# One transformer layer on eight cores: loads of the head in pieces of 256 KB in order of use, own rows read as a strided operand of x, and the V units of the first pair done in the head

## The edit

The transfers of the head become 15 pieces of 256 KB (512 columns), each with a semaphore of its own, in the order Wk, first half of x, Wv, second half of x, Wq; two pieces share a slot of the raw buffer, which grows from 4 slots to 5. The tables for the first half of the keys come behind Wv, those of the queries and of the second half behind Wq. The tensor of the own rows is gone: on every core the columns of x are ordered so that its own row is the first of each eight, and the Q units read it as the stationary operand with a stride of 8 columns, in all groups. The tables and the mask follow that order. All four V units of the first pair are computed in the head, in another order of matmuls; the later pairs get two units in each of the groups 0 to 4 and one in the groups 5 and 6. ScalarE, VectorE and GpSimd take the head's work in a new order, and 11 warm-up products replace 16.

```diff
-RAW_SLOTS = 4
-EXTRA_SLOTS = 2
-LATE_SLOT = RAW_SLOTS + EXTRA_SLOTS
-WARM_UP = 16
+RAW_SLOTS = 5
+LATE_SLOT = RAW_SLOTS
+WARM_UP = 11
...
+LATER_V = [(pair, t) for pair in range(1, PAIRS) for t in range(0, NT, 2)]
 def v_units(g):
-    pair, first = (g + 1) // 2, (g + 1) % 2 * 4
-    return [(pair, first), (pair, first + 2)] if g > 0 else [(0, 4), (0, 6)]
+    first = min(2 * g, g + GROUPS - 3)
+    return LATER_V[first:first + (2 if g < GROUPS - 3 else 1)]
...
+HEAD = [("wk", 0)] + [("xt", 0, c) for c in range(NC)] + [("wv", 0, 0), ("wv", 0, 1)] + \
+       [("xt", 1, c) for c in range(NC)] + [("wq", 0, c) for c in range(NC)]
+HALF_ITEM = ITEM // 2
+TABLES_BEHIND = [("wv", 0, 1), ("wq", 0, 3), ("wq", 0, 3)]
 def weight_items():
-    items = [("wk", 0), ("xt", 0, 0), ("xt", 0, 1), ("wv", 0), ("xo", 0), ("wq", 0, 0), ("wq", 0, 1), ("xt", 1, 0),
-             ("xt", 1, 1), ("wk", 1), ("wq", 1, 0), ("wq", 1, 1)]
+    items = HEAD + [("wk", 1), ("wv", 1), ("wq", 1, 0), ("wq", 1, 1)]
...
-        if g % 2 == 0 and g // 2 + 1 < PAIRS:
-            items += [("wv", g // 2 + 1)]
+        if g % 2 == 1 and g // 2 + 2 < PAIRS:
+            items += [("wv", g // 2 + 2)]
...
+POOL_HEAD = {("xt", 1, 1), ("xt", 1, 3), ("wq", 0, 0)}
+DVE_LO = {item for item in HEAD if item not in POOL_HEAD} | {("wo", GROUPS - 1, 1), ("f", 8)} | \
          {("f", n) for n in range(F_EARLY, F_ITEMS) if n % 3}
...
@@ ScalarE, the head @@
-            for item in (("wk", 0), ("xt", 0, 0), ("xt", 0, 1), ("wv", 0), ("xo", 0), ("wq", 0, 0)):
+            for item in [("wk", 0)] + [("xt", 0, c) for c in range(NC)] + [("wv", 0, 0), ("wv", 0, 1)]:
                 weight_hi(item)
             k_turn(0, 0)
+            weight_hi(("xt", 1, 0))
+            weight_hi(("xt", 1, 1))
+            v_hi(0, 0)
+            weight_hi(("xt", 1, 2))
+            k_hi(0, 0)
+            weight_hi(("xt", 1, 3))
+            weight_hi(("wq", 0, 0))
+            v_hi(0, 2)
             weight_hi(("wq", 0, 1))
-            v_hi(0, 0)
-            weight_hi(("xt", 1, 0))
-            k_hi(0, 0)
-            weight_hi(("xt", 1, 1))
-            v_hi(0, 2)
+            weight_hi(("wq", 0, 2))
+            k_turn(0, 1)
+            weight_hi(("wq", 0, 3))
+            k_hi(0, 1)
+            weight_hi(("wk", 1))
+            v_hi(0, 4)
             q_hi(0)
-            k_turn(0, 1)
-            weight_hi(("wk", 1))
-            weight_hi(("wq", 1, 0))
+            v_hi(0, 6)
+            weight_hi(("wv", 1))
...
@@ VectorE, the head @@
             k_times_cos(0, 0)
+            weight_lo(("xt", 1, 0))
             k_sum(0, 0)
             v_lo(0, 0)
+            weight_lo(("xt", 1, 2))
+            k_lo(0, 0)
+            v_lo(0, 2)
+            weight_lo(("wq", 0, 1))
+            weight_lo(("wq", 0, 2))
+            weight_lo(("wq", 0, 3))
+            k_times_cos(0, 1)
             q_rotary(0)
-            weight_lo(("xt", 1, 1))
-            k_lo(0, 0)
-            dve.wait_ge(table_in[1], 48)
+            k_sum(0, 1)
+            v_lo(0, 4)
+            k_lo(0, 1)
+            dve.wait_ge(mask_in, 16)
             nc.vector.tensor_copy(mask[:, T - SPAN:T], mask_raw).then_inc(mask_done, 1)
-            v_lo(0, 2)
             q_lo(0)
-            k_times_cos(0, 1)
+            v_lo(0, 6)
...
@@ TensorE @@
             def q_unit(g):
                 unit = ("q", g, 0)
                 acc = open_bank(unit)
-                if g == 0:
-                    pe.wait_ge(*lo_ready(("xo", 0)))
                 for c in range(NC):
-                    if c % 2 == 0:
-                        pe.wait_ge(*lo_ready(("wq", g, c // 2)))
-                    last = three(acc, cols(xO, c * OWN, OWN), cols(wq, c * REP * HD, REP * HD), c == 0, c == NC - 1)
+                    if g == 0 or c % 2 == 0:
+                        pe.wait_ge(*lo_ready(("wq", g, c if g == 0 else c // 2)))
+                    last = three(acc, [t[:, c * T:(c + 1) * T:CORES] for t in xT], cols(wq, c * REP * HD, REP * HD), c == 0, c == NC - 1)
                 last.then_inc(x_done, 1)
...
             k_unit(0, 0)
             v_unit(0, 0)
-            q_unit(0)
             v_unit(0, 2)
             k_unit(0, 1)
+            q_unit(0)
+            v_unit(0, 4)
             q_turn(0)
+            v_unit(0, 6)
             for g in range(GROUPS - 1):
-                va, vb = v_units(g)
+                *va, vb = v_units(g)
...
                 if g > 0:
                     weighted(g - 1)
-                else:
-                    v_unit(*va)
                 scores(g, 2)
                 scores(g, 3)
                 k_unit(g + 1, 0)
-                if g > 0:
-                    v_unit(*va)
+                for v in va:
+                    v_unit(*v)
                 k_unit(g + 1, 1)
                 q_unit(g + 1)
                 v_unit(*vb)
```

More of the change, by code:

```diff
@@ L74, in pe_units @@
 def pe_units():
-    units = [("k", 0, 0), ("v", 0, 0), ("q", 0, 0), ("v", 0, 2), ("k", 0, 1), ("qt", 0, 0)]
+    units = [("k", 0, 0), ("v", 0, 0), ("v", 0, 2), ("k", 0, 1), ("q", 0, 0), ("v", 0, 4), ("qt", 0, 0), ("v", 0, 6)]
     for g in range(GROUPS - 1):
-        va, vb = v_units(g)
-        units += [("o", g - 1, 0), ("k", g + 1, 0), ("v",) + va] if g > 0 else [("v",) + va, ("k", g + 1, 0)]
+        *va, vb = v_units(g)
+        units += [("o", g - 1, 0)] if g > 0 else []
+        units += [("k", g + 1, 0)] + [("v",) + v for v in va]
         units += [("k", g + 1, 1), ("q", g + 1, 0), ("v",) + vb, ("qt", g + 1, 0), ("r", g, 0)]
@@ L143, in raw_slot @@
         turn = (n - first) % (RAW_SLOTS + 1)
-        return LATE_SLOT if turn == RAW_SLOTS else (first - LATE_SLOT + turn) % RAW_SLOTS
-    return n if n < RAW_SLOTS + EXTRA_SLOTS else (n - RAW_SLOTS - EXTRA_SLOTS) % RAW_SLOTS
+        return LATE_SLOT if turn == RAW_SLOTS else (first - len(HEAD) + turn) % RAW_SLOTS
+    return n // 2 if n < len(HEAD) else (n - len(HEAD)) % RAW_SLOTS
 def last_in_slot(item):
-    before = [i for i in ITEMS[:ITEM_NO[item]] if raw_slot(i) == raw_slot(item)]
-    return before[-1] if before else None
+    before = [i for i in ITEMS[len(HEAD):ITEM_NO[item]] if raw_slot(i) == raw_slot(item)]
+    if before:
+        return before[-1:]
+    return [i for i in HEAD if raw_slot(i) == raw_slot(item)] if raw_slot(item) < RAW_SLOTS else []
 def loads_of_slot(item):
-    return sum(raw_slot(i) == raw_slot(item) for i in ITEMS[:ITEM_NO[item] + 1])
+    return sum(raw_slot(i) == raw_slot(item) for i in ITEMS[len(HEAD):ITEM_NO[item] + 1])
 def f_items(kind, j):
@@ L177, in layer_kernel @@
         xT = [sb(f"xT_{s}", [NC * T], F32R) for s in ("hi", "lo")]
-        xO = [sb(f"xO_{s}", [NC * OWN], F32R) for s in ("hi", "lo")]
         wk = [sb(f"wk_{s}", [NC * HD], F32R) for s in ("hi", "lo")]
@@ L203, in layer_kernel @@
         nxT = [t[:, 0:NC * OWN] for t in Q]
-        actT = [[K[side][:, 0:512], K[side][:, 512:1024], O[side][:, 0:512], xO[side][:, 0:256]] for side in range(2)]
+        actT = [[K[side][:, 0:512], K[side][:, 512:1024], O[side][:, 0:512], wk[side][:, 0:256]] for side in range(2)]
         act, silu = probs[:, 0:INTER], [cosk[:, 0:HALF], cosk[:, HALF:T]]
@@ L221, in item_columns, with head_raw @@
         def item_columns(item):
-            return 512 if item[0] in ("wk", "xo") else ITEM
+            return HALF_ITEM if item[0] == "wk" or item in HEAD else ITEM
+        def head_raw(n):
+            slot, at = n // 2, n % 2 * HALF_ITEM
+            if slot < RAW_SLOTS:
+                return raw[:, slot, at:at + HALF_ITEM]
+            at += (slot - RAW_SLOTS) * ITEM
+            return probs[:, at:at + HALF_ITEM]
         def item_raw(item):
+            if item in HEAD:
+                return head_raw(HEAD.index(item))
             slot = raw_slot(item)
@@ L241, in item_place @@
             if kind == "xt":
-                return xT[side][:].rearrange("p (c t) -> p c t", c=NC)[:, 2 * item[2]:2 * item[2] + 2,
-                                                                       n * HALF:(n + 1) * HALF]
+                at = item[2] * T + n * HALF
+                return xT[side][:, at:at + HALF]
+            if item in HEAD and kind in ("wv", "wq"):
+                return {"wv": wv, "wq": wq}[kind][side][:, item[2] * HALF_ITEM:(item[2] + 1) * HALF_ITEM]
             if kind in ("wq", "wo"):
@@ L246, in item_place @@
                 return (wq if kind == "wq" else wo)[side][:, part * ITEM:(part + 1) * ITEM]
-            return {"wk": wk, "xo": xO, "wv": wv}[kind][side][:]
+            return {"wk": wk, "wv": wv}[kind][side][:]
         def item_source(item):
             kind, n = item[0], item[1]
[L251 to L254, removed]
+            if item in HEAD and len(item) == 3:
+                pieces = {"wq": wq_i, "xt": xt_i}[kind][n, item[2] // 2] if kind != "wv" else wv_i[n]
+                at = item[2] % 2 * HALF_ITEM
+                return pieces[:, at:at + HALF_ITEM]
+            if kind in ("wq", "wo"):
```

(115 more changed lines are left out.)

20 lines of the change are left out of this document (5 added, 15 removed).

## The program it belongs to

```python
q = (x @ wq).reshape(B, T, H, HD).transpose(0, 2, 1, 3)      # T = 1024, HID = 512, H = 32, HD = 128
k = (x @ wk).reshape(B, T, KV, HD).transpose(0, 2, 1, 3)     # KV = 8
v = (x @ wv).reshape(B, T, KV, HD).transpose(0, 2, 1, 3)
q = q * cos + rotate_half(q) * sin
k = k * cos + rotate_half(k) * sin
scores = einsum('bhtd,bhsd->bhts', q, repeat(k, 4)) / sqrt(HD)
att = softmax(where(tril, scores, -inf))
x = layernorm(x + einsum('bhts,bhsd->bhtd', att, repeat(v, 4)) @ wo)
nx = x * rsqrt(mean(x * x) + 1e-5) * ln_w
x = layernorm(x + (silu(nx @ gate_w.T) * (nx @ up_w.T)) @ down_w.T)
```

## The kernel as it stood

| what | value |
|---|---|
| time, median of 3 (lowest to highest) | 283.4 us (282.85 to 285.14) |
| the profiled execution: time, span | 282.64 us, 280.8 us |
| spans of the cores | 276.7 to 280.8 us |
| TensorE matmul busy | 256.9 us (91%), 1471 instructions |
| VectorE, ScalarE, GpSimd busy | 202.8, 170.6, 168.6 us (72%, 61%, 60%) |
| DMA | 45.90 MB, mean 163 GB/s |
| chain that ended last | PE 49%, DMA 13%, DVE 12%, issue 11%, ACT 6%, POOL 6% |

### Profiler output for the unedited kernel

One profiled execution on the slowest core, in us unless ns is written; L12 is line 12 of the kernel. 1 busy time (PEld: TensorE's weight loads), 2 busy tenths in 40 slices (PEclk: granted clock), 3 DMA queues, 4 the chain that ended last, 5 costly groups with the idle time before them and its releaser, 6 DMA issues.

```text
span 280.8 us, 4251 instructions; the slowest of 8 cores (276.7 to 280.8 us)
## 1 busy us (share of the span) xinstructions
PE 256.9 (91%) x1471; PEld 224.5 (80%) x1471; DVE 202.8 (72%) x273; ACT 170.6 (61%) x271; POOL 168.6 (60%) x96
## 2 busy tenths in 40 slices
PE   7688779989899999999999999999999788997992
PEld 7477668988698888988888988889898667885881
DVE  2448677864995897679599778896887662787953
ACT  4444645687547756856696478577659695642430
POOL 0124553759747971987298389839576987383400
PEclk9999979999999999999999999999999999999999
DMA  7995153724377358543832854486469757467400
GB/s 184 299 319 171 59 159 84 157 98 118 79 188 230 67 116 274 154 98 78 299 90 63 239 212 96 102 299 192 98 128 331 232 192 246 149 221 239 140 0 37
DMA packets 27669, 45.90 MB, mean 163 GB/s; under 512 B 6656, under 2 KB 17792, under 8 KB 27648
## 3 DMA queue, kind: packets, MB, share of 16 engines
q1 hardware_dynamic: 27648, 45.63, 54.7%
HBM read 36.18 MB, written 0.26 MB: 130 GB/s over the span
## 4 chain that ended last, share of the span: by engine, by line
PE 49%; DMA 13%; DVE 12%; issue 11%; ACT 6%; POOL 6%; SPq 3%; DVEq 0%; ACTq 0%; POOLq 0%
PE X L962 9%; PE X L964 9%; PE X L963 9%; DMA raw<-xt_items_in 6%; DMA raw<-wq_items_in 5%; PE S L962 3%; PE S L963 3%; PE S L964 3%; PE Y L962 3%; PE Y L964 3%; PE Y L963 3%; DVE probs L742 3%; SPq L425 2%; DVE O_lo L807 2%; POOL wo_lo L464 2%
## 5 line engine op out<-in xcount | busy, mean ns | idle before, releaser
L464 POOL TENSOR_TENSOR wq_lo<-raw,wq_hi 128x1024 fp32r<-128x1024 f32 x17 | 42.5, 2513 | 36.8 <-ACT wq_hi L519 25.1
L742 DVE STREAM_TRANSPOSE probs<-probs 128x256 f32<-128x256 f32 (+3 forms) x28 | 37.8, 1352 | 22.7 <-ACT probs L529 14.5
L962 PE MATMUL X<-wv_hi,xT_hi 128*128 128x256 f32 x128 | 36.7, 286 | 4.0 <-DVE wv_lo L718 1.9
L964 PE MATMUL X<-wv_hi,xT_lo 128*128 128x256 f32 x128 | 36.2, 283 | 0.0
L963 PE MATMUL X<-wv_lo,xT_hi 128*128 128x256 f32 x128 | 36.2, 283 | 0.0
L471 POOL TENSOR_TENSOR k_rot<-k_rot,sink 128x512 f32<-128x512 f32 x16 | 22.2, 1388 | 19.5 <-ACT k_rot L541 14.2
L464 POOL TENSOR_TENSOR wo_lo<-raw,wo_hi 128x1024 fp32r<-128x1024 f32 x14 | 33.5, 2415 | 0.2 <-ACT wo_hi L519 0.2
L529 ACT ACTIVATE probs<-S,neg_max 128x256 f32<-128x256 f32 (+3 forms) x32 | 25.2, 791 | 10.4 <-DVE neg_max L726 10.3
L726 DVE CUSTOM_DVE_ANT_0 S<-S,mask 128x256 f32<-128x256 f32 (+3 forms) x32 | 26.3, 829 | 5.5 <-PE S L964 5.0
L962 PEld LDWEIGHTS X<-wv_hi,xT_hi 128*128 128x128 f32 x128 | 24.5, 191 | 6.5 <-DVE wv_lo L718 2.3
L962 PE MATMUL X<-xT_hi,wk_hi 128*128 128x512 f32 x64 | 25.3, 395 | 1.8 <-POOL xT_lo L464 1.0
(11 more groups left out here) (192 smaller groups left out, 737.2 us busy)
## 6 DMA issues: line engine op xcount, KB each, us to landing
raw<-f_items_in SPq DMA_DIRECT2D x17, 512.0 KB, 4.6
raw<-wq_items_in SPq DMA_DIRECT2D x15, 512.0 KB, 6.2
raw<-wo_items_in SPq DMA_DIRECT2D x15, 512.0 KB, 6.6
PT_lo<-probs SPq DMA_DIRECT2D x28, 128.0 KB, 2.6
PT_lo<-probs SPq DMA_DIRECT2D x28, 96.0 KB, 2.4
raw<-wk_items_in SPq DMA_DIRECT2D x8, 256.0 KB, 2.7
raw<-xt_items_in SPq DMA_DIRECT2D x4, 512.0 KB, 9.4
raw<-wv_items_in SPq DMA_DIRECT2D x4, 512.0 KB, 7.4
```

Source lines behind the costliest of these rows:

```text
L464: nc.gpsimd.tensor_tensor(item_place(item, 1), item_view(item), item_place(item, 0).bitcast(F32), ALU.subtract).then_inc(w_lo_pool, 1)
L742: nc.vector.transpose(turned.rearrange("p (b k i) -> p k b i", b=P // Q32, i=Q32), p_cols(g, u).rearrange("p (k i b) -> p k b i", b=P // Q ...
L962: nc.tensor.matmul(acc, ah, bh, start=start, stop=False)
L964: return nc.tensor.matmul(acc, al, bh, start=False, stop=stop)
```

## Expected

The prediction took transfers and the splits behind them to bound the head, and TensorE the rest from about 50 us. 4 + 3 + 0.5 - 2 gave 5.5 to 6 us, hence 277.5 us, 273 to 284 in 8 of 10 cases.

## Timing with the edit

The edit saved 0.59% of the run time.

The kernel after takes 281.97 us (median of 14 runs, 280.99 to 284.21), the kernel before 283.69 us in the same comparison (282.85 to 285.62): a ratio of 0.9941, 95% interval 0.9912 to 0.9969. The change is faster by 0.6%, about 1.7 us. In the later runs of this study many executions had cores at a granted clock near 0.88; they are left out, so that few times remain there, and the experiments are read from profiles and from the mean span of the cores of undisturbed dies (a die is four of the eight cores; 278.9 us for the kernel before over 29 dies, 277.5 us for the kernel after over 28, each with a standard error of 0.2 us).

The account below looks back on a forecast made before the run.

Parts of the forecast that it names:

- an earlier third score tile: Head: the third score tile, which began at 37.16 us, was to begin at about 33 us, a gain of 4 us.
- a V unit more: Head: one more V unit done by the third score tile, 3.0 us of TensorE work that leaves two later groups.
- 0.5 to 1 us of clock: From 32 to 40 us: the granted clock of 0.86 was to come back in part, gaining 0.5 to 1 us.
- new costs: Added transfers to issue, smaller splits with more fixed cost, and a wait for the first exponential: 2 us lost.
- The first products: Head: smaller pieces were to start them about 1.5 us sooner and close the 1.89 us wait before the first V unit.
- The second half of x: Head: 1408 KB less ahead of this transfer, 4.7 us at 302 GB/s; the head waited for its landing at 21.5 us.
- 11 more transfers: Transfers the change was said to add for issue, one part of the 2 us of added costs.
- A microsecond saved in the head should nearly all reach the end: From about 50 us on TensorE has no gaps (31.00 of 31.00 us busy), so head savings should nearly all last.
- The strided operand: Q units' loads in 8 groups: spacing 0.23 to 0.35 us would lose 11.5 us, time about 289 us; slower by over 1%: 0.17.

## Afterwards

### Why the prediction was right about the head and wrong about the end

The prediction was 277.5 us by a gain of 5.5 to 6 us; the kernel takes 282.0 us and gained 1.7 us. A group is the work for one of the eight key heads, the head is what stands ahead of the groups, and a V unit is one of the sixteen pieces in which V is computed, 24 products and 2.87 us each; the change moved two of them into the head, out of the groups 5 and 6. The main cause is group 6, the last group that prepares another one: it is as long with one V unit as with two, 25.87 against 25.83 us, so the V unit that the head took out of it, 2.87 us of TensorE work, became waiting. When TensorE computed a K unit of 2.75 us twice in its place, the group grew by 0.3 us only, and with the V units taken from the groups 1 and 2 in place of 5 and 6 the mean span of the cores (first to last instruction of a core) fell by 1.7 us with the same work in all.

- **The size of the head's gain: right in the sum, not in the terms.** Forecast were 4 us by an earlier third score tile, 3 us by a V unit more, 0.5 to 1 us of clock, less 2 us of new costs. At the first K unit of group 1 TensorE was 4.8 us ahead, at the scores of group 2 5.0 us. But the tile came only 0.8 us earlier (34.68 against 35.48 us, mean of the cores; the 37.16 us of the prediction is the latest of the eight). The first products start 2.4 us sooner, where 1.5 us was forecast, but of that 0.5 us was left at the first V unit (12.44 against 12.98 us), which still waits for its weights. The second half of x is no longer waited for, as forecast, but TensorE had lost less to it than the 4.7 us by which it was to land sooner: with products of V and Q to do until then, it waited 0.2 us for it on core 0 and 1.0 us on the slowest core, and 2.5 us for the low part of K made from it. In place of those 2.5 us it now waits 1.4 us for the first exponential. Behind the first V unit TensorE itself is now what the head consists of: on core 0 it runs from 12.15 to 36.4 us with two gaps, 0.45 us for Wq and 1.44 us for the first exponential, where the kernel before waits up to 2.5 us at a time. The rest of the gain is the V unit and the clock: tiles three and four of group 0 took 3.6 us before, with a clock of 0.79 or 0.86 from 32 to 40 us on six of the eight cores, and take 2.5 us now, 1.1 us by means of the cores. The 11 more transfers among the new costs are 6: the loads of the head are 15 where they were 9, and the tables and the mask are 7 transfers in both.
- **"A microsecond saved in the head should nearly all reach the end": the step that failed.** It rested on a stretch from 143 to 174 us in which TensorE had no gap. That stretch lies in the groups 4 and 5 of the kernel before, and up to the end of group 4 the step held: 5.2 us were still ahead at the scores of group 5. But the V units left the groups 5 and 6, and a stretch without a gap does not say how short it gets when work is taken out of it. In group 5 one unit gave 1.8 of its 2.87 us (25.44 to 23.60 us), with a wait of 0.6 us for the rotated Q in place of the rest and 0.2 us for the stride; in group 6 it gave nothing. That group ends with a chain off TensorE: the split of Wq on GpSimd, a load queued behind it, the transfers of the probabilities queued behind the load, VectorE up to the low part of K. The kernel before already waited for it there, 0.8 us, on two of its eight cores. When those transfers were issued ahead of the load, the group fell by 0.6 us, with no matmul changed. What then ends it is another chain off TensorE, from the first K unit through the rotation of K, and no run took that one out.
- **The strided operand: the mechanism was named, the size was over.** As the strongest way to slower the prediction had a spacing of 0.35 us between products and 11.5 us lost, and left it out of the sum. A load of every eighth column takes about 330 ns in place of 188, but the spacing of the Q products rises only from 0.227 to 0.245 us, 0.21 us in each of the 8 units. With the first 128 columns read in place of every eighth one the groups lost it again, and the mean span fell by 0.7 us. The Trainium skill (SBUF — State Buffer, the note on "cachelines" under Door 1) says that reads that touch a new 16-byte line each time pay a penalty, and that fp32 may stride by 4 elements for free. The trace agrees: eight fp32 columns are 32 bytes apart, and the load takes 330 ns against 188; no run has a stride of 4. By the Trainium skill (TensorE: Matmul & The Clock Gate, Back-to-back issue gap) the spacing of products is set by load and product together, pipelined. The trace agrees in that a load 140 ns longer adds 18 ns to the spacing.
- **The range** of 273 to 284 us held the time, by its upper part; a change within 1%, which is what came, had been given a chance of 0.13.

In sum: 5 us ahead at group 2; group 5 lost 1.0 us of its V unit's 2.87 us, stride included, group 6 all of it, 2.9 us; the steps between and behind move the balance by 0.3 us. That leaves the 1.4 us that the last product is earlier. The time is that of the slowest core, and the eight spans of the profiled execution differ by 5 us, for two things that the trace shows. Group 0 takes 21.9 us on the cores 3 and 7 and 23.2 to 24.5 us on the other six, where TensorE waits 1.1 to 2.3 us for the low part of Q. And the granted clock is lower for a while at different places: group 1 takes 28.4 us on the cores 4 and 6, which waited longest ahead of it (1.9 and 2.3 us) and whose clock is 0.83 and 0.90 from 50 to 60 us, and 26.9 to 27.4 us on the others, which have 1.00 there; from the last group's scores to the last product it is 64.1 to 64.2 us on the cores 1 to 3, whose clock is below 0.90 from 220 to 230 us, and 62.6 to 62.7 us on the five with 1.00. So 1 or 2 us less in the mean need not show in the slowest core; what brings the clock down at these places stays open.

### What to carry to other kernels

A busy share of 31 in 31 us says that work ahead of that stretch is worth its length there; it does not say what the stretch gives back when work is taken out of it. When a change takes work out of a stretch, ask what ends it when the work is gone. Before work is taken from a stage, look whether a chain through other engines and queues is as long as the stage; adding a filler of the same length to the stage tells in one run, since a stage that does not grow is not bound by the engine that does the filler. When work can be advanced, take it from the stage without waits, not from the last one in order: here that was worth 1.7 us of the mean span, though the time of the slowest core does not show it yet.

### What the runs showed that was not expected

A strided stationary operand (every eighth fp32 column) costs 1.75 times the load, 188 to 330 ns, and hides almost wholly behind products of 512 columns: 18 ns of it are left in the spacing.

VectorE's sum in the rotation of K takes 0.69 us or four times that, by what GpSimd does. Core 6, after, VectorE and then GpSimd (start us, us, line, operation):

```profile
200.84 0.69 DVE L796 TENSOR_TENSOR k_cos<-k_cos,k_rot 128x512 f32<-128x512 f32 x1
...
206.11 2.84 DVE L796 TENSOR_TENSOR k_cos<-k_cos,k_rot 128x512 f32<-128x512 f32 x1 [0.18 <-POOL k_rot L501]
```

```profile
206.04 2.37 POOL L494 TENSOR_TENSOR V_lo<-raw,V_hi 128x1024 fp32r<-128x1024 f32 x1
```

The long one stands in the chain that ends group 6, and it ends 0.5 us after GpSimd's split of a feed-forward weight, which started just ahead of it. It is the rule in this trace: of the 128 such sums on the eight cores, 76 begin while an instruction of GpSimd runs, and 75 of them end 0.55 us after that instruction, which makes 0.8 to 2.85 us; the other 52 take 0.68 or 0.69 us. The Trainium skill (SBUF — State Buffer, SBUF: two separate sides) says that on the engines' side only the port pair shared by VectorE and GpSimd causes contention; the two durations agree with that. No run here moved that split away, so what the group would take without it was not tried.
